# Graph-attention projection from one fp32 product to three fp32r products of split operands, one room for projected rows, other load order and engine orders

## The diff under test

- `gw` is split once, by VectorE, into `gwh` and `gwl` (fp32r, high part and rest). ScalarE's copy of the mixed rows becomes `uth` (fp32r), and a new VectorE step `ut_low` writes `utl`, the rest, from PSUM. `wu` does three fp32r matmuls for each one it did. What reads or overwrites `big_k` or `ut` waits for `utl_ready`.
- `wh` has one room; the raw `gw` is loaded into `gpw`'s room, and the second staging area for weights is `u[2:4]` in place of `wh`.
- The first two weight loads are issued ahead of the load of the second job's x.
- The first `mlp1` waits for `htl` by half instead of whole.
- The orders of steps on TensorE, ScalarE, VectorE and GpSimd are other ones for nearly every kind of slot.

```diff
-        gw = sb("gw", [P, KD, D])
+        gwh = sb("gwh", [P, KD, D], F32R)
+        gwl = sb("gwl", [P, KD, D], F32R)
-        wh = sb("wh", [P, 2, T, D])
-        ut = sb("ut", [P, KD, NT])
+        wh = sb("wh", [P, T, D])
+        uth = sb("uth", [P, KD, NT], F32R)
+        utl = sb("utl", [P, KD, NT], F32R)
+        gw = gpw[:, :, :].rearrange("p t n -> p (t n)").rearrange("p (k d) -> p k d", k=KD)
-        stage = [u[:, 0:2, :, :].rearrange("p a t d -> p (a t d)"), wh[:, :, :, :].rearrange("p a t d -> p (a t d)")]
-        beta_tmp = u[:, 2, 0:LAYERS, :]
+        stage = [u[:, 0:2, :, :].rearrange("p a t d -> p (a t d)"), u[:, 2:4, :, :].rearrange("p a t d -> p (a t d)")]
+        beta_tmp = wh[:, 0:LAYERS, :]
...
         def gat_room(n):
-            return wh[:, buf_of(n) % 2]
+            return wh[:, :, :]
...
+            load_weight(0)
+            load_weight(1)
             load_x(1)
-            load_weight(0)
...
                     sp_eng.dma_start(flat(g1_row), row(g1, LAYERS * D)).then_inc(S["beta_in"], 16)
-                    load_weight(1)
                     load_x(2)
...  ScalarE, ut_out and gat_leaky
-                        act.activation(ut[:, k], big_k[:, k], ACT.Copy).then_inc(S["ut_ready"], 1)
+                        act.activation(uth[:, k], big_k[:, k], ACT.Copy).then_inc(S["ut_ready"], 1)
-                    if group_of(j.gat_wh) >= 2:
-                        act.wait_ge(S["out_added"], upto_gat(j.gat_wh, 2) - 4)
+                    if group_of(j.gat_wh) >= 1:
+                        act.wait_ge(S["out_added"], upto_gat(j.gat_wh, 2) - 2)
...  TensorE, mlp1
-                if m == 0:
+                if m == 0 and q > 0:
                     pe.wait_ge(S["htl_ready"], upto(q, KD))
...
                 for k in range(KD):
+                    if m == 0 and q == 0:
+                        pe.wait_ge(S["htl_ready"], k + 1)
...  TensorE, wu
-                    pe.wait_ge(S["ut_ready"], upto_gat(j.gat_wh, KD))
+                    pe.wait_ge(S["utl_ready"], upto_gat(j.gat_wh, KD))
+                    pe.wait_ge(S["gw_split"], 2)
...
                     for t in range(T):
                         for k in range(KD):
-                            a = pe.matmul(wh_banks(j)[:, t], ut[:, k, t * P:(t + 1) * P], gw[:, k], start=(k == 0),
-                                          stop=(k == KD - 1))
+                            n = slice(t * P, (t + 1) * P)
+                            pe.matmul(wh_banks(j)[:, t], uth[:, k, n], gwh[:, k], start=(k == 0 and t % 2 == 0),
+                                      stop=False, skip_group_check=True)
+                            pe.matmul(wh_banks(j)[:, t], uth[:, k, n], gwl[:, k], start=False, stop=False,
+                                      skip_group_check=True)
+                            a = pe.matmul(wh_banks(j)[:, t], utl[:, k, n], gwh[:, k], start=False,
+                                          stop=(k == KD - 1), skip_group_check=True)
...  TensorE, order of the slot "project"
                     first_half(1)
                     first_half(2)
                     au()
+                    second_half(0)
                     probs_turn()
+                    first_half(3)
+                    mixing()
+                    second_half(1)
+                    first_half(4)
+                    first_half(5)
+                    pair_spread()
+                    second_half(2)
+                    first_half(6)
+                    z_turn()
+                    wu()
+                    second_half(3)
+                    first_half(7)
+                    next_half()
+                    second_half(4)
+                    second_half(5)
+                    last_half(6)
-                    second_half(0)
-                    second_half(1)
-                    mixing()
-                    second_half(2)
-                    pair_spread()
-                    first_half(4)
-                    first_half(5)
-                    wu()
-                    z_turn()
-                    first_half(6)
-                    first_half(7)
-                    second_half(3)
-                    second_half(4)
-                    second_half(5)
-                    next_half()
-                    last_half(6)
...  VectorE, new step
+                def ut_low():
+                    if j.gat_wh is None:
+                        return
+                    for k in range(KD):
+                        dve.wait_ge(S["ut_ready"], upto_gat(j.gat_wh, KD, k + 1))
+                        dve.tensor_tensor(utl[:, k], big_k[:, k], uth[:, k].bitcast(F32), ALU.subtract).then_inc(
+                            S["utl_ready"], 1)
...  VectorE, wa_columns (once)
+                    dve.tensor_copy(gwh[:, :, :], gw).then_inc(S["gw_split"], 1)
+                    dve.wait_ge(S["gw_split"], 1)
+                    dve.tensor_tensor(gwl[:, :, :], gw, gwh[:, :, :].bitcast(F32), ALU.subtract).then_inc(
+                        S["gw_split"], 1)
...  VectorE, tail, and the slot "project"
                     at(0, u_statistics)
+                    at(0, ut_low)
...
                     at(1, edges)
+                    at(1, ut_low)
...
+                    at(2, ut_low)
...
+                    at(3, ut_low)
...
                 elif j.kind == "project":
                     gl_part(1)
-                    gl_part(2)
+                    ut_low()
                     probs_out()
                     mlp_statistics()
+                    gl_part(2)
+                    gl_part(3)
```

More of the change, by code:

```diff
@@ L583, in _ @@
                 elif j.kind == "plain":
+                    spread_columns()
                     mlp_deviation()
-                    spread_columns()
                     mix_deviation()
@@ L612, in _ @@
                 elif j.kind == "project":
+                    mlp_deviation()
                     spread_columns()
-                    mlp_deviation()
                     mix_deviation()
@@ L622, in _ @@
                     mlp_deviation()
+                    u_deviation()
                     mix_deviation()
                     u_sum()
-                    u_deviation()
                     h_rows()
@@ L802, in _ @@
                     at(1, u_columns)
+                    at(1, scores_out)
                     at(1, gat_leaky)
-                    at(1, scores_out)
                     at(2, ut_out)
@@ L829, in _ @@
                     gelus(4)
+                    wa_out()
                     mix_norm()
-                    wa_out()
                     gelus(5)
@@ L842, in _ @@
                     gelus(3)
+                    gelus(4)
                     mlp_norm()
-                    gelus(4)
                     mix_norm()
@@ L863, in _ @@
                     turned_rows(1)
+                    gelus(7)
                     u_norm()
-                    gelus(7)
                     exps()
@@ L880, in _ @@
                     next_gelu()
+                    gat_exp()
                     exps()
-                    gat_exp()
                     out_norm(j.gat_out)
@@ L885, in _ @@
                     gelus(1)
+                    ut_out()
                     gelus(2)
-                    ut_out()
                     gelus(3)
@@ L890, in _ @@
                     gelus(4)
+                    mix_norm()
                     gelus(5)
-                    mix_norm()
                     turned_rows(0)
+                    turned_rows(1)
                     gelus(6)
-                    turned_rows(1)
                     gelus(7)
                     exps()
+                    gat_leaky()
                     next_gelu()
-                    gat_leaky()
                 elif j.kind == "last but one":
@@ L918, in _ @@
                     gelus(3)
+                    gelus(4)
+                    out_norm(j.gat_out)
+                    gelus(5)
+                    gat_exp()
                     u_norm()
-                    gelus(4)
-                    gelus(5)
-                    out_norm(j.gat_out)
                     gelus(6)
                     gelus(7)
-                    gat_exp()
         @block.tensor
@@ L1045, in au @@
                     elif before.gat_wh is not None:
-                        pe.wait_ge(S["ut_ready"], upto_gat(before.gat_wh, KD))
+                        pe.wait_ge(S["utl_ready"], upto_gat(before.gat_wh, KD))
                     for k in range(KD):
@@ L1219, in _ @@
                 elif j.kind == "plain":
+                    first_half(1)
+                    first_half(2)
+                    probs_turn()
+                    second_half(0)
+                    mixing()
+                    first_half(3)
+                    first_half(4)
+                    second_half(1)
+                    first_half(5)
+                    pair_spread()
+                    second_half(2)
+                    second_half(3)
+                    z_turn()
[5 more added lines that the diff above has]
```

(108 more changed lines are left out.)

18 lines of the change are left out of this document (4 added, 14 removed).

## The computation

```python
x = _layernorm(x + _L0_gnn_ref(x, adj, ...), axis=-1)      # 3 layers
# _L1_gnn_ref(h, W, a, adj):
Wh = jnp.matmul(h, W)                                       # 256 x 256 weight W
e = _leaky(Wh @ a1 [:, :, None] + Wh @ a2 [:, None, :])     # leaky: slope 0.2
e = jnp.where(adj > 0, e, -9e15)
attention = jax.nn.softmax(e, axis=1)
h_prime = jnp.einsum('bij,bjf->bif', attention, Wh)
x = _layernorm(x + _leaky(h_prime), axis=-1)
```

## Where the time went without the edit

| what | value |
|---|---|
| median of three runs | 1383.71 us |
| the profiled execution | 1382.23 us, span 1380.4 us, granted clock 0.993 |
| TensorE busy | 1342.0 us, 97% |
| VectorE busy | 1067.4 us, 77% |
| ScalarE busy | 1046.3 us, 76% |
| GpSimd busy | 682.7 us, 49% |
| chain that ended last | TensorE 92% of it, VectorE 2%, GpSimd, DMA, ScalarE and "issue" 1% each |
| DMA, mean | 39 GB/s over the span, 277 GB/s in the first fortieth |

### Its profile

One profiled execution on the slowest core, in us unless ns is written; L12 is line 12 of the kernel. 1 busy time (PEld: TensorE's weight loads), 2 busy tenths in 40 slices (PEclk: granted clock), 3 DMA queues, 4 the chain that ended last, 5 costly groups with the idle time before them and its releaser, 6 DMA issues.

```text
span 1380.4 us, 25994 instructions
## 1 busy us (share of the span) xinstructions
PE 1342.0 (97%) x8986; PEld 1170.2 (85%) x8986; DVE 1067.4 (77%) x3419; ACT 1046.3 (76%) x1709; POOL 682.7 (49%) x585
## 2 busy tenths in 40 slices
PE   4999999999999999999999999999999999999986
PEld 2888888888888888898888888888888888888885
DVE  6888767778786886878878696877878778687674
ACT  3788777787787877887788787877777787787765
POOL 3243543554554364546645463365645545464654
PEclk9999999999999999999999999999999999999998
DMA  8210001021101000021210101011220000002011
GB/s 277 82 47 9 9 16 27 9 62 59 36 13 31 9 28 9 13 85 43 62 32 5 31 13 32 8 47 43 60 68 9 28 16 13 23 13 70 1 40 65
DMA packets 61872, 53.21 MB, mean 39 GB/s; under 512 B 19720, under 2 KB 59948, under 8 KB 61740
## 3 DMA queue, kind: packets, MB, share of 16 engines
q1 hardware_dynamic: 61740, 51.54, 13.0%
HBM read 30.56 MB, written 8.39 MB: 28 GB/s over the span
## 4 chain that ended last, share of the span: by engine, by line
PE 92%; DVE 2%; POOL 1%; DMA 1%; ACT 1%; issue 1%; ACTq 0%; DVEq 0%; POOLq 0%
PE ff L954 13%; PE hid L944 13%; PE ff L958 13%; PE ff L956 13%; PE hid L946 12%; PE hid L945 12%; PE big L1137 4%; PE side L1088 3%; PE big L1148 3%; PE big L1049 2%; PE side L1165 1%; DMA xb<-in_x_dram 1%; PE ff L1088 1%; PE side L1118 1%; DVE unread L1387 1%
## 5 line engine op out<-in xcount | busy, mean ns | idle before, releaser
L645 ACT ACTIVATE gh<-hid,cols 128x512 fp32r<-128x512 f32 x384 | 265.1, 690 | 254.3 <-PE hid L946 247.9
L954 PE MATMUL ff<-w2h,gh 128*128 128x256 f32 x1536 | 442.2, 288 | 3.1 <-DVE gl L1413 3.1
L958 PE MATMUL ff<-w2h,gl 128*128 128x256 f32 x1536 | 434.3, 283 | 0.0
L956 PE MATMUL ff<-w2l,gh 128*128 128x256 f32 x1536 | 432.5, 282 | 0.0
L1413 DVE TENSOR_TENSOR gl<-hid,gh 128x512 fp32r<-128x512 f32 x336 | 230.3, 687 | 111.2 <-ACT hid L646 110.7
L944 PE MATMUL hid<-hth,w1h 128*128 128x512 f32 x768 | 311.7, 406 | 3.0 <-DVE htl L1640 3.0
L954 PEld LDWEIGHTS ff<-w2h,gh 128*128 128x128 f32 x1536 | 289.6, 189 | 25.2 <-DVE gl L1413 12.8
L946 PE MATMUL hid<-hth,w1l 128*128 128x512 f32 x768 | 303.7, 395 | 0.0
L945 PE MATMUL hid<-htl,w1h 128*128 128x512 f32 x768 | 303.3, 395 | 0.0
L956 PEld LDWEIGHTS ff<-w2l,gh 128*128 128x128 f32 x1536 | 289.8, 189 | 6.3
L958 PEld LDWEIGHTS ff<-w2h,gl 128*128 128x128 f32 x1536 | 289.2, 188 | 0.0
(11 more groups left out here) (130 smaller groups left out, 2221.6 us busy)
## 6 DMA issues: line engine op xcount, KB each, us to landing
xs<-xb SPq DMA_DIRECT2D x96, 128.0 KB, 2.4
u<-in_x_dram SPq DMA_DIRECT2D x16, 512.0 KB, 4.9
xb<-in_x_dram SPq DMA_DIRECT2D x15, 512.0 KB, 3.8
out_dram<-u SPq DMA_DIRECT2D x12, 512.0 KB, 3.2
u<-in_L_gnn_W_dram SPq DMA_DIRECT2D x3, 1024.0 KB, 7.1
wh<-in_L_gnn_W_dram SPq DMA_DIRECT2D x3, 1024.0 KB, 7.1
adj_a<-in_adj_dram SPq DMA_DIRECT2D x16, 128.0 KB, 4.3
adj_t<-in_adj_dram SPq DMA_DIRECT2D x16, 128.0 KB, 2.3
```

The costliest lines, as they stand in the source:

```text
L645: act.activation(gh[:, m % 4], hid[:, m % 2], ACT.Gelu, bias=cols[:, c:c + 1])
L954: pe.matmul(ff[:, t], gh[:, m % 4, n], w2h[:, l, m], start=(m == 0 and t % 2 == 0), stop=False, skip_group_check=True)
L956: pe.matmul(ff[:, t], gh[:, m % 4, n], w2l[:, l, m], start=False, stop=False, skip_group_check=True)
L958: a = pe.matmul(ff[:, t], gl[:, m % 4, n], w2h[:, l, m], start=False, stop=(m == M - 1), skip_group_check=True)
```

## A guess before measuring

The prediction took TensorE, 97% busy, to bound the kernel. Its terms, -6.8 (projections in MLP slots) + 0.5 (tail) - 0.5 (start) - 2 (new orders), summed to -8.8 us, so 1375 us, range 1366 to 1382.

## Measured

Change in run time: -0.24%.

The changed kernel takes 1379.26 us (median of 8 runs, 1376.12 to 1380.49), the kernel before, in runs beside it, 1381.96 us (8 runs, 1381.0 to 1384.21). The ratio is 0.9976, 95% interval 0.9967 to 0.9984: faster, by about 3.3 us by the ratio (the medians lie 2.7 us apart), where 8.8 us were forecast. The time lies inside the stated range, but the gain is less than half of the forecast one.

What follows compares the result with a forecast made beforehand.

Steps and rivals of the forecast that it cites:

- TensorE bounds the slots and a shorter product comes off the end nearly one for one: Twelve projections in MLP slots: three fp32r products take 2.88 us instead of 3.45, 0.57 us less each, 6.8 us in all.
- the other new orders bring 2 us: Orders of steps: may remove a few short gaps and switches between kinds of products, -2 us, an estimate with little under it.
- the forecast's remaining terms: Forecast without the orders' -2 us: projections in MLP slots -6.8 us, tail +0.5 us, start -0.5 us.
- the start gains 0.5 us: Start: first MLP product begins earlier, weights come sooner, but x of the second job later; counted as -0.5 us.
- its piece of 0.6 us: Start: the first MLP product can begin after half of `htl`, 0.6 us earlier.
- the tail ends 0 to +1 us longer: Tail: VectorE's subtraction, about 0.69 us a half, eats the 0.57 us saved; three such steps, 0 to +1 us altogether.
- VectorE's 22 us of extra work could stall TensorE by all of it: MLP and next mixing: low parts wait behind VectorE's added work, giving 1397 us; slower by over 0.2% had chance 0.09.

## Looking back

### Why the prediction fell short

**The main cause.** The kernel gained 3.3 us where 8.8 us were forecast. Most of what is missing comes from the new orders of steps outside the twelve MLP slots that hold a projection (the project slots): forecast to bring 2 us, they lengthened their slots by 2.8 us in the traces, which is 4.8 of the 5.5 us. With them put back the kernel took 1374.41 us.

**That TensorE bounds the slots and a shorter product comes off the end nearly one for one: right in the changed kernel, but only with its new order of the project slots.** Forecast were 0.57 us in each of twelve slots, 6.8 us in all. The twelve slots went from 367.97 to 360.91 us, 7.1 us. With the plain product put back in the new order they took 367.11 us and the kernel 1385.94 us, so the new order alone gains next to nothing there. And with all orders put back and the three products kept, a project slot took 30.62 us, against 30.67 before the change, and the kernel 1383.32 us: the gain needs both. The prediction read only TensorE's rows and had no term for this; that both came in one change was luck for its 6.8 us. In the old order ScalarE's gelu and norm lasted 3.29 us from the start of the projection (in the trace before, 523.71 to 527.00 us), just under the 3.45 us of the old product, and by the rows became the next limit. In the new order ScalarE norms ahead of that gelu and TensorE transposes ahead of the projection; which of the two frees the 0.57 us was not tested by itself. A rival, that VectorE's new subtraction holds back the norm, is out: with the subtraction left out the slots kept 30.61 to 30.65 us. The Trainium skill ("FP8 and Floating Point Precision", TensorE Precision Notes) says that a true fp32 product takes four passes through the array; the trace comes near that: 3.45 us / 8 = 0.431 us for a product of 256 columns, 3.6 times the 0.12 us of an fp32r product.

**That the other new orders bring 2 us: the step that failed, and the main cause of the shortfall.** The prediction called this term an estimate with little under it, and it had the wrong sign. Outside the project slots the orders cost 2.8 us by the slots' lengths (the slots not named here gave back 0.3 us). The last MLP slot went from 22.10 to 24.22 us; VectorE does two norms' statistics back to back there ahead of a gelu's low part, and TensorE waits 0.88 and 0.55 us for low parts. The two slots behind the first went from 50.86 to 51.58 us. With all orders but the project slots' put back, these stretches were at 22.18 and 50.86 us, the project slots stayed at 30.04 us, and the kernel took 1374.41 us (four runs), ratio 0.9958 (0.9941 to 0.9974), against 0.9976 (0.9967 to 0.9984) as changed. By that ratio the gain without the other orders is 5.8 us, where the forecast's remaining terms come to 6.8 us. The two intervals overlap a little, so the size of the cost in the whole time is less sure than in the slots; at the same mean clock of 0.996, three runs each, it is 2.8 us (1377.1 against 1374.3 us). With the last slot's orders alone put back the kernel took 1378.15 us, hardly less than changed: the slot gave 1.84 us, and a longer stretch of low granted clock in the tail took it back in that kernel.

**That the start gains 0.5 us: its piece of 0.6 us was right, the sum is not settled.** From the first mixing product to the first MLP product the kernel before took 13.93 us; in all seven traces with the wait for half of `htl` it took 13.32 to 13.34 us, in old and new orders alike. What the prediction left unpriced is the early load of 2 MB of weights. The second job's adjacency block is queued behind it, and VectorE's step on that block, which stands ahead of the first job's masked probabilities, started at 16.62 to 18.56 us in six traces with the weights ahead, against 15.71 us before. The first MLP product began at 31.03 to 32.98 us, on average at 31.89 us, against 31.76 us before, so on average the one about eats the other. The trace of the changed kernel is a late one: 32.62 us, and its first MLP slot ended at 63.48 us against 61.55 us before. The kernel with only the last slot's orders put back has the same start, and in its trace the two were 31.03 and 60.37 us. Of these 3.1 us between two equal starts, 1.6 us lie ahead of the first product, and the rest behind it, where the stretch of low granted clock fell differently (0.88 and 0.95 over 30 to 40 and 40 to 50 us, against 0.83 and 1.00). With the weight loads put back the first product began at 31.02 us and the kernel took 1378.21 us, ratio 0.9983 (0.9973 to 0.9992), no different from the changed one; the loads' share of the shortfall, at most 1 us, stays open.

**That the tail ends 0 to +1 us longer: near, once the clock is allowed for.** It went from 49.48 to 48.86 us. The first of its four projections waits 2.57 us for VectorE's subtraction, and that wait is gone with the subtraction left out. In the later three, the way from `au` (the mixing ahead of the projection) to the first product of the projection takes 3.45 us instead of 2.72 us (VectorE's subtraction), and the projection up to what follows 2.97 us instead of 3.56 to 3.7 us. The granted clock hides the rest: before, it was low for longer in the tail (0.66 over 1340 to 1350 us; after, 0.83 over 1330 to 1340 us). By the steps that ran low in one trace and at full speed in the other it cost 3.05 us before (tail scores 3.44 instead of 1.81 us, `au` 3.29 instead of 1.87) and 1.28 us after (a projection of 4.25 instead of 2.97 us). So at like clock the tail is about 1 us longer, the upper end of the forecast; this is worked out from one trace of each kernel, and the forecast had no term for the wait of 2.57 us.

**That VectorE's 22 us of extra work could stall TensorE by all of it: it did not.** VectorE was busy for 45 us more, and TensorE waited for the new low part `utl` four times only, all in the tail, 5.5 us together. In the old order, too, a project slot was as long without the subtraction as with it, 30.6 us.

**The size of the noise.** Single runs of one kernel spread over 3 to 6 us with the granted clock: the runs of the kernel before took 1381.4 us (median) at a mean clock of 0.996 and 1382.8 us at 0.993, and the changed kernel 1377.1 and 1379.6 us. At a like clock of 0.996 the change is worth 4.3 us (three runs of it), and the variant with the project slots' order alone, at 1374.3 us (three runs), 7.2 us. These differences are good to about 1 us: the kernel before took 1380.3 us (median) in twelve runs at 0.995.

### What to carry to other kernels

- When the bounding engine's step is shortened, ask what the other engines do during that step. Here a chain of 3.3 us on ScalarE fitted under a product of 3.45 us and not under one of 2.9 us, and most of the gain turned into a wait.
- New orders are no lump: each kind of slot has its own balance. A table of slot lengths, one row for each kind, showed which orders to keep (the project slot's) and which to leave (the last slot's).
- A load moved forward moves others back. Ask which step uses the delayed load first, here a mask step that stood ahead of the first job's probabilities. And take more than one trace of a start before calling a shift a cost: two kernels with the same start ended their first slot 3.1 us apart.

### What the runs showed of the hardware

The granted clock fell to the lower of its two levels (1.2 of 2.4 GHz) once around the first MLP products (0.66 over 30 to 40 us before), once or more in the tail, after stretches in which TensorE had waited (2.57 us just ahead of 1335 us in the changed kernel), and at the end of each kernel. Length and place differ between kernels: PEclk was 1.00, 0.66 in two successive windows of 10 us of the tail before, 0.83, 1.00 after, and 0.67, 0.86 with the last slot put back, whose ten runs had mean clocks of 0.990 to 0.993 where the changed kernel reached 0.996 in three of eight. At the low level three fp32r products of the projection took 0.64 us instead of 0.36 us. In the variant with the last slot put back that ate a gain of 1.84 us in the slot; why the clock fell for longer there was not settled.

VectorE's extra busy time is only half the new subtraction (32 x 0.69 = 22 us). Another 15.5 us is one old step that runs slower in the changed kernel. The group of the leaky step of the pair scores, first of the kernel before, then of the changed one (columns as in the page's costliest groups):

```profile
L1601 DVE SCALAR_TENSOR_TENSOR ss<-ss 128x256 f32<-128x256 f32 x48 | 25.3, 526 | 5.0
```
```profile
L1624 DVE SCALAR_TENSOR_TENSOR ss<-ss 128x256 f32<-128x256 f32 x48 | 40.8, 849 | 5.0
```

The same 48 instructions of the same shape took 0.85 us instead of 0.53 us each. For the most part the order of the project slots does it: with all orders back the mean was 0.53 us again, with the project slots alone in the new order 0.82 us, and with the plain product in the new orders 0.88 us. The traces also show what it meets. In eleven of the 12 project slots of the changed kernel the step takes 1.66 to 1.74 us instead of 0.42 us and runs under a long elementwise step of GpSimd:

```profile
523.95 2.41 POOL L507 TENSOR_TENSOR xb<-xb,be_row 128x1024 f32<-128x1024 f32 x1
524.90 1.74 DVE L1624 SCALAR_TENSOR_TENSOR ss<-ss 128x256 f32<-128x256 f32 x1
```

VectorE's step ends at 526.64 us, 0.28 us after GpSimd's at 526.36 us. All 20 leaky steps of the changed kernel that took over 0.6 us end 0.28 to 0.29 us after such a GpSimd step, and so do the 9 of the kernel before. The GpSimd step shown took 2.41 us, no longer than in the kernel before (2.42 us at most). The addition ahead of the leaky step (`ss<-side,sc`), which reads `side` from PSUM, took its usual 0.41 us under the same GpSimd step. In the twelfth project slot, at 934 us, GpSimd's step started 0.06 us after the leaky step. There the leaky step kept its 0.43 us, and the subtraction two steps on took 1.91 us instead of 0.43 us, again ending 0.28 us after GpSimd. Eleven project slots are 30.03 to 30.06 us long and that one is 30.52 us; that it is longer for this reason is not shown. The other eleven show no loss from it.
